# Layer zero's Mn and Mm projections as 64x64 tiles in the four quarters of the array

## The edit

Mn and Mm are each made with eight 64x64 products per group: each takes 64 rows of the array (one batch of a pair) and 64 of its columns, so that four of them, in two PSUM banks, name the four quarters of the array. The two fills of Mn (and of Mm) become one step. With it, a batch sits elsewhere in `mn` and `mm`: index i of the scores is batch `batch_of(i)`, by which v0 is read, and the state of layer zero is written to two pieces of token columns with a stride in place of one stretch; the signal that it is ready is given once, after the last pair, in place of once for each half. The orders of a group and of the prologue are written anew.

```diff
@@ -81,23 +81,21 @@
         return [("E", name, i)]
 
     o = [("SC", 0)]
-    o += H(0) + L(0) + p("V1", 0) + p("K3", 0) + nxt(("ST", 0)) + p("Q1", 0) + H(1) + p("V3", 0) + copied("V1", 0)
-    o += copied("K3", 0) + L(1) + copied("V3", 0) + S(1, 0) + S(1, 1) + S(1, 2) + S(1, 3) + X(1, 0) + p("Q1", 1) + p("V1", 1)
-    o += S(1, 4) + S(1, 5) + X(1, 1) + copied("V1", 1) + X(1, 2) + X(1, 3) + T(1, 0) + X(1, 4) + S(1, 6) + S(1, 7) + T(1, 1)
-    o += p("V3", 1) + nxt(("ST", 1)) + nxt(("ST", 2)) + A(1, 0) + X(1, 5) + X(1, 6) + A(1, 1) + X(1, 7) + copied("V3", 1)
-    o += T(1, 2) + T(1, 3) + nxt(("ST", 3)) + nxt(("MV", 0)) + p("K2", 0) + p("AT1", 0) + copied("AT1", 0) + f("V0", 0)
-    o += A(1, 2) + A(1, 3) + p("O1", 0) + copied("K2", 0) + H(2) + f("V0", 1) + nxt(("E", "V0", 1)) + p("AT1", 1) + L(2)
-    o += copied("AT1", 1) + nxt(("E", "V0", 0)) + p("K2", 1) + p("Q2", 0) + p("O1", 1) + copied("Q2", 0) + H(3) + p("V2", 0)
-    o += L(3) + S(2, 0) + S(2, 1) + S(2, 2) + S(2, 3) + copied("V2", 0) + X(2, 0) + X(2, 1) + f("Mn", 0) + p("Q2", 1)
-    o += p("K3", 1) + X(2, 2) + X(2, 3) + T(2, 0) + S(2, 4) + S(2, 5) + S(2, 6) + S(2, 7) + T(2, 1) + f("Mn", 1)
-    o += nxt(("E", "Mn", 1)) + X(2, 4) + f("Mm", 0) + f("Mm", 1) + p("V2", 1) + X(2, 5) + nxt(("E", "Mm", 1))
-    o += copied("V2", 1) + X(2, 6) + A(2, 0) + A(2, 1) + X(2, 7) + T(2, 2) + f("cT", 0) + f("cT", 1) + T(2, 3) + S(0, 0)
-    o += S(0, 1) + f("nT", 0) + f("nT", 1) + X(0, 0) + p("AT2", 0) + X(0, 1) + S(0, 2) + S(0, 3) + A(2, 2) + A(2, 3)
-    o += p("O2", 0) + X(0, 2) + X(0, 3) + f("xT", 0) + f("xT", 1) + T(0, 0) + T(0, 1) + S(0, 4) + S(0, 5) + T(0, 2) + T(0, 3)
-    o += S(0, 6) + S(0, 7) + X(0, 4) + p("AT2", 1) + f("K1", 0) + X(0, 5) + X(0, 6) + X(0, 7) + S(3, 0) + p("O2", 1)
-    o += X(3, 0) + A(0, 0) + A(0, 1) + nxt(("E", "K1", 0)) + A(0, 2) + A(0, 3) + T(0, 4) + T(0, 5) + T(0, 6) + T(0, 7)
-    o += T(3, 0) + p("XN", 0) + S(3, 1) + f("K1", 1) + X(3, 1) + p("XN", 1) + nxt(("E", "K1", 1)) + p("PV", 0) + T(3, 1)
-    o += A(0, 4) + A(0, 5) + copied("PV", 0) + A(0, 6) + A(0, 7) + p("PV", 1)
+    o += H(0) + nxt(("ST", 0)) + L(0) + p("V3", 0) + p("K3", 0) + nxt(("ST", 1)) + p("Q1", 0) + H(1) + p("V1", 0)
+    o += copied("K3", 0) + nxt(("ST", 2)) + L(1) + S(1, 0) + S(1, 1) + S(1, 2) + S(1, 3) + X(1, 0) + p("Q1", 1) + p("V1", 1)
+    o += X(1, 1) + X(1, 2) + S(1, 4) + S(1, 5) + copied("V1", 1) + X(1, 3) + T(1, 0) + S(1, 6) + S(1, 7) + X(1, 4) + T(1, 1)
+    o += X(1, 5) + X(1, 6) + p("V3", 1) + X(1, 7) + A(1, 0) + nxt(("ST", 3)) + A(1, 1) + T(1, 2) + nxt(("MV", 0)) + T(1, 3)
+    o += p("K2", 0) + p("AT1", 0) + copied("K2", 0) + A(1, 2) + A(1, 3) + p("O1", 0) + f("V0", 0) + H(2) + L(2) + p("AT1", 1)
+    o += p("K2", 1) + p("Q2", 0) + p("O1", 1) + H(3) + p("V2", 0) + L(3) + S(2, 0) + S(2, 1) + X(2, 0) + S(2, 2) + S(2, 3)
+    o += p("Q2", 1) + X(2, 1) + copied("Q2", 1) + X(2, 2) + p("K3", 1) + f("V0", 1) + X(2, 3) + T(2, 0) + S(2, 4) + S(2, 5)
+    o += T(2, 1) + f("xT", 0) + f("xT", 1) + X(2, 4) + S(2, 6) + S(2, 7) + X(2, 5) + p("V2", 1) + f("Mn", 0) + f("Mn", 1)
+    o += f("Mm", 0) + f("Mm", 1) + X(2, 6) + A(2, 0) + A(2, 1) + X(2, 7) + f("cT", 0) + f("cT", 1) + T(2, 2) + f("nT", 0)
+    o += f("nT", 1) + T(2, 3) + S(0, 0) + S(0, 1) + p("AT2", 0) + A(2, 2) + X(0, 0) + X(0, 1) + A(2, 3) + S(0, 2) + S(0, 3)
+    o += T(0, 0) + T(0, 1) + p("O2", 0) + X(0, 2) + p("AT2", 1) + X(0, 3) + copied("AT2", 1) + S(0, 4) + S(0, 5) + T(0, 2)
+    o += T(0, 3) + S(0, 6) + S(0, 7) + A(0, 0) + A(0, 1) + A(0, 2) + X(0, 4) + X(0, 5) + A(0, 3) + X(0, 6) + S(3, 0)
+    o += p("O2", 1) + X(0, 7) + T(0, 4) + T(0, 5) + T(0, 6) + T(0, 7) + X(3, 0) + p("XN", 0) + f("K1", 0) + S(3, 1) + T(3, 0)
+    o += A(0, 4) + A(0, 5) + A(0, 6) + X(3, 1) + A(0, 7) + p("PV", 0) + T(3, 1) + p("XN", 1) + f("K1", 1)
+    o += nxt(("E", "K1", 1)) + p("PV", 1)
     return o
 
 def front_order():
@@ -117,14 +115,14 @@
     def f(name, i):
         return [("P", name, i)]
 
-    o = p("MT") + [("ON", 0)] + p("GT") + [("WB", 0)] + p("MS") + [("ST", 0)] + [("ST", 1)] + [("ST", 2)] + [("ST", 3)]
-    o += [("MV", 0)] + f("xT", 0) + f("xT", 1) + f("cT", 0) + f("cT", 1) + [("NB", 0)] + p("Wq1", "W0T", "Wk1", "Wv1")
-    o += [("TG", 0)] + [("NM", 1)] + p("Wo1") + [("NM", 0)] + p("Wq2") + f("nT", 0) + f("nT", 1) + p("W0") + [("KB", 1)]
-    o += f("Mn", 0) + f("Mn", 1) + f("Mm", 0) + f("Mm", 1) + p("Wk2", "Wv2") + f("K1", 0) + p("VB1", "Wo3T") + [("S", 0, 0)]
-    o += [("S", 0, 1)] + [("X", 0, 0)] + [("X", 0, 1)] + [("S", 0, 2)] + [("S", 0, 3)] + [("X", 0, 2)] + f("V0", 0)
-    o += f("V0", 1) + [("X", 0, 3)] + [("T", 0, 0)] + [("T", 0, 1)] + [("S", 0, 4)] + [("S", 0, 5)] + [("T", 0, 2)]
-    o += [("T", 0, 3)] + [("X", 0, 4)] + [("X", 0, 5)] + [("S", 0, 6)] + [("S", 0, 7)] + p("Wo2") + [("X", 0, 6)]
-    o += [("A", 0, 0)] + [("A", 0, 1)] + [("KB", 2)] + [("A", 0, 2)] + [("A", 0, 3)] + [("X", 0, 7)] + p("M3", "VW3", "VB2")
+    o = [("WB", 0)] + p("MT", "MS") + [("ST", 0)] + [("ST", 1)] + p("W0T", "GT") + [("ST", 2)] + [("ST", 3)] + [("MV", 0)]
+    o += f("cT", 0) + f("cT", 1) + f("xT", 0) + f("xT", 1) + p("Wq1") + [("NB", 0)] + p("Wk1") + [("TG", 0)] + p("Wv1")
+    o += [("NM", 1)] + p("Wo1") + [("ON", 0)] + p("W0") + [("NM", 0)] + p("Wq2", "Wk2", "Wv2") + f("Mn", 0) + f("Mn", 1)
+    o += f("Mm", 0) + f("Mm", 1) + f("nT", 0) + f("nT", 1) + p("Wo3T", "Wo2") + [("S", 0, 0)] + [("S", 0, 1)] + [("KB", 1)]
+    o += [("S", 0, 2)] + [("S", 0, 3)] + f("V0", 0) + [("X", 0, 0)] + [("X", 0, 1)] + f("V0", 1) + [("X", 0, 2)]
+    o += [("X", 0, 3)] + [("T", 0, 0)] + [("T", 0, 1)] + [("S", 0, 4)] + [("S", 0, 5)] + [("T", 0, 2)] + [("T", 0, 3)]
+    o += [("S", 0, 6)] + [("S", 0, 7)] + [("X", 0, 4)] + [("A", 0, 0)] + [("X", 0, 5)] + [("X", 0, 6)] + [("X", 0, 7)]
+    o += [("A", 0, 1)] + [("KB", 2)] + p("M3", "VB1", "VW3") + f("K1", 0) + p("VB2") + [("A", 0, 2)] + [("A", 0, 3)]
     o += [("T", 0, 4)] + [("T", 0, 5)] + [("T", 0, 6)] + [("T", 0, 7)] + [("OB", 1)] + f("K1", 1) + [("A", 0, 4)]
     o += [("A", 0, 5)] + [("A", 0, 6)] + [("A", 0, 7)] + [("OB", 2)]
     return o
@@ -291,6 +289,10 @@
         def half_of(t, h):
 
             return t[:].rearrange("f k (p q c) -> f q k p c", p=NP, q=2)[:, h]
+
+        def batch_of(i):
+
+            return 4 * (i // 2 % 2) + 2 * (i % 2) + i // 4
 
         def by_pairs(o):
             return o[:].rearrange("f (k p c) -> f k p c", k=NK, p=NP)
@@ -463,7 +465,7 @@
 
             def proj_step(g, step, last):
                 _, name, i = step
-                if name in ("xT", "cT", "nT") and i:
+                if name in ("xT", "cT", "nT", "Mn", "Mm") and i:
                     return
                 used = {"O1": [("P", "AT1", i)], "O2": [("P", "AT2", i)], "PV": [("T", 3, i)]}.get(name, [])
                 if name in ("AT1", "AT2"):
@@ -473,7 +475,7 @@
                 if name == "K1":
                     used = fronts("nT") + ([("P", "Wk1", 0)] if g is None else [])
                 o, signal = start_fill(g, step, last, consumed=used, front=fronts("nT") if name in ("V1", "K2", "V2") and i == 0 else ())
-                if name in ("xT", "cT", "nT"):
+                if name in ("xT", "cT", "nT", "Mn", "Mm"):
                     o2, signal2 = start_fill(g, ("P", name, 1), last)
                 if g is None and i == 0 and name in ("xT", "cT", "V0"):
                     pe.wait_ge(group_loaded, 48)
@@ -489,8 +491,15 @@
                             pe.wait_ge(x_normed, 1)
                         else:
                             pe.wait_ge(normed, g + 2)
-                    for q in range(2):
-                        mm_ = pe.matmul(o[:, D * q:D * q + D], w0T[:, wi, :], src[:, 2 * i + q, :], start=True, stop=True)
+                    pe.sem_inc(pe_held, 1)
+                    for n in range(2):
+                        for c in range(2):
+                            for to, done, rows in ((o, signal, slice(0, C)), (o2, signal2, slice(C, 2 * C))):
+                                mm_ = pe.matmul(to[C * c:C * c + C, D * n:D * n + D], w0T[rows, wi, rows], src[rows, 2 * n + c, :],
+                                                start=True, stop=True)
+                                if n == 1 and c == 1:
+                                    mm_.then_inc(done, 1)
+                    return
                 elif name == "V0":
                     for q in range(2):
                         for s in range(2):
@@ -683,7 +692,7 @@
                         for s in range(2):
                             for q in range(2):
                                 t0 = D * (i % 2) + P * s + C * u
-                                mm_ = pe.matmul(o[C * q:C * q + C, cols], probsT[:, at + q, t0:t0 + C], v0[:, i, s, :],
+                                mm_ = pe.matmul(o[C * q:C * q + C, cols], probsT[:, at + q, t0:t0 + C], v0[:, batch_of(i), s, :],
                                                 start=s == 0, stop=s == 1)
                     if i % 2:
```

(9 more changed lines are left out.)

## The program it belongs to

```python
def _L0_xattn_ref(x_c, x_s, Wn, bn, Wm, bm, Wl, bl, Wo, bo):
    ...
    def _conv1x1(W, b, x):
        return jnp.einsum('oc,bct->bot', W, x) + b[None, :, None]
    Mn = _conv1x1(Wn, bn, _inorm(x_c))
    Mm = _conv1x1(Wm, bm, _inorm(x_s))
    A = jax.nn.softmax(jnp.einsum('bct,bcs->bts', Mn, Mm), axis=-1)
    Ml = _conv1x1(Wl, bl, x_s)
    Mo = jnp.einsum('bcs,bts->bct', Ml, A)
    return _conv1x1(Wo, bo, Mo) + x_c
...
x = _L0_xattn_ref(x, ctx_2048, ...)
x = _L1_xattn_ref(x, ctx_2048, mask_BxS2_bf1, ...)   # 16 heads of 16, layer norm of the context
x = _L2_xattn_ref(x, ctx_2048, mask_BxS2_bf1, ...)   # the same with other weights
x = _L3_xattn_ref(x, ctx_2048, ...)                  # one head of 256, residual
```

## The kernel as it stood

| | before |
|---|---|
| median of 3 runs | 654.77 us (653.04 to 654.82) |
| the profiled execution | 653.5 us, span 651.7 us |
| TensorE matmul (PE) busy | 624.0 us, 96% |
| TensorE weight load (PEld) busy | 570.8 us, 88% |
| VectorE (DVE) busy | 484.4 us, 74% |
| ScalarE (ACT) busy | 490.0 us, 75% |
| chain of waits that ended last, by engine | PE 87%, ACT 6%, DVE 3%, DMA 2%, issue 1% |
| mean granted TensorE clock | 0.995 |

### One profiled run, no edit

One profiled execution on the slowest core, in us unless ns is written; L12 is line 12 of the kernel. 1 busy time (PEld: TensorE's weight loads), 2 busy tenths in 40 slices (PEclk: granted clock), 3 DMA queues, 4 the chain that ended last, 5 costly groups with the idle time before them and its releaser, 6 DMA issues.

```text
span 651.7 us, 21937 instructions
## 1 busy us (share of the span) xinstructions
PE 624.0 (96%) x8899; PEld 570.8 (88%) x8899; DVE 484.4 (74%) x1069; ACT 490.0 (75%) x945; POOL 121.2 (19%) x136
## 2 busy tenths in 40 slices
PE   1899999999999999999999999999999999999996
PEld 1788999989998999989999899999999899998885
DVE  5676878676975978768786778769687687867475
ACT  1898778876885959867788768859598577886682
POOL 3602330106001070103401060010701024000000
PEclk9899999999999999999999999999999999999999
DMA  5420000210020000210002100200002100000000
GB/s 157 141 70 2 3 3 2 70 35 2 1 71 33 3 1 2 70 34 2 2 2 70 34 1 2 71 33 2 2 2 70 34 2 1 3 2 34 2 3 33
DMA packets 18484, 18.07 MB, mean 28 GB/s; under 512 B 1828, under 2 KB 18340, under 8 KB 18404
## 3 DMA queue, kind: packets, MB, share of 16 engines
q1 hardware_dynamic: 18024, 16.55, 7.9%
q0 software_dynamic: 320, 0.26, 0.2%
q10 hardware_dynamic: 60, 0.01, 0.0%
HBM read 12.63 MB, written 4.19 MB: 26 GB/s over the span
## 4 chain that ended last, share of the span: by engine, by line
PE 87%; ACT 6%; DVE 3%; DMA 2%; issue 1%; SPq 1%; DVEq 0%; ACTq 0%
PE psum L392 12%; PE psum L394 11%; PE psum L393 11%; PE psum L617 10%; PE psum L693 9%; PE psum L637 8%; PE psum L686 4%; PE psum L493 4%; PE psum L605 4%; PE psum L514 2%; PE psum L526 2%; PE psum L627 2%; PE psum L497 2%; PE psum L458 2%; DMA kbd<-in_L_xattn_Wo_dram 1%; PE psum L460 1%
## 5 line engine op out<-in xcount | busy, mean ns | idle before, releaser
L1018 DVE TENSOR_TENSOR shifted<-psum,negmax 128x512 f32<-128x512 f32 x128 | 88.5, 692 | 10.3 <-ACT work L816 5.2
L816 ACT ACTIVATE work<-shifted 128x512 f32<-128x512 f32 x128 | 77.6, 634 | 19.4 <-DVE shifted L1018 19.0
L1014 DVE TENSOR_REDUCE negmax<-psum 128x8 f32<-128x512 f32 x128 | 87.4, 683 | 4.3 <-PE psum L617 4.1
L833 ACT ACTIVATE work<-psum,group_mask 128x512 f32<-128x512 f32 x128 | 80.0, 694 | 1.7 <-PE psum L637 1.5
L777 ACT ACTIVATE work<-psum,const 128x512 f32<-128x512 f32 x64 | 40.5, 685 | 43.3 <-PE psum L394 43.3
L617 PE MATMUL psum<-kbd,work 64*128 64x128 f32 x1024 | 67.9, 279 | 0.7 <-issue 0.4
L637 PE MATMUL psum<-const,work 64*128 64x64 f32 x1536 | 65.3, 225 | 2.4 <-ACT work L816 1.2
L617 PEld LDWEIGHTS psum<-kbd,work 64*128 64x128 f32 x1024 | 61.2, 187 | 6.0 <-issue 3.3
L693 PEld LDWEIGHTS psum<-v,work 128*64 128x64 f32 x2048 | 62.4, 138 | 4.3 <-issue 0.3
L693 PE MATMUL psum<-v,work 128*64 128x34 f32 x2048 | 66.1, 225 | 0.0
L637 PEld LDWEIGHTS psum<-const,work 64*128 64x128 f32 x1536 | 57.0, 139 | 9.0 <-issue 7.0
(11 more groups left out here) (185 smaller groups left out, 1705.2 us busy)
## 6 DMA issues: line engine op xcount, KB each, us to landing
x_raw<-in_x_dram SPq DMA_DIRECT2D x8, 512.0 KB, 4.0
c_raw<-in_ctx_dram SPq DMA_DIRECT2D x8, 512.0 KB, 4.8
out_dram<-attn SPq DMA_DIRECT2D x16, 256.0 KB, 2.1
mrow_u<-in_mask_dram SPq DMA_DIRECT2D x8, 64.0 KB, 4.4
kbd<-in_L_xattn_Wq_dram SPq DMA_DIRECT2D x2, 256.0 KB, 7.0
kbd<-in_L_xattn_Wk_dram SPq DMA_DIRECT2D x2, 256.0 KB, 7.2
kbd<-in_L_xattn_Wv_dram SPq DMA_DIRECT2D x2, 256.0 KB, 7.3
kbd<-in_L_xattn_Wo_dram SPq DMA_DIRECT2D x2, 256.0 KB, 7.9
```

The lines of the kernel that those rows point to most:

```text
L816: act.activation(e, shifted[:, i % 2, :].rearrange("t (c k) -> t c k", c=NK), ACT.Exp).then_inc(exps, 1)
L833: act.activation(probsT[:, at, :], o[:], ACT.Copy, scale=group_mask[:, i:i + 1]).then_inc(free, 1)
L1014: dve.tensor_reduce(negmax[:, i % 2, :], sv, AX_X, ALU.max, negate=True).then_inc(rowmax, 1)
L1018: dve.tensor_tensor(shifted[:, i % 2, :].rearrange("t (j k) -> t j k", k=C), sv, negmax[:, i % 2, :].unsqueeze(2).broadcast_to([P, NJ, C]) ...
```

## On the chip

Change in run time: -1.7%.

The changed kernel takes 643.19 us (median of 4 runs, 642.63 to 643.45), the kernel before 654.59 us on the same chip: a ratio of 0.9828, 95% interval 0.9816 to 0.9840. The difference of the medians is 11.4 us.

A forecast was written before the change was run, and what follows sets the result against it. TensorE, busy 74.70 of 75 us, was taken as the bound; 8 x 1.7 = 13.6 us saved, about 2 us given back, written as 654.8 - 11.8 = 643 us, with 637 to 651 in 8 of 10 cases.

The forecast's parts named there:

- The main cause: Mn and Mm: four quarter tiles run at once, an instruction starting every 54 ns, a group needing 1.73 us instead of 3.45.
- The bound: TensorE, busy 74.70 of 75 us, bounds the kernel; time taken off it shortens the kernel if VectorE and ScalarE keep up.
- The saving: Mn and Mm on TensorE: 1.7 us off each of seven loop groups and the prologue, 8 x 1.7 = 13.6 us.
- what was given back for changes of shape and pace: About 2 us of the saving returned for changes of tile shape and for pace above 54 ns.
- one group's worth: Prologue: 1.7 us saved as in a loop group; its low clock could give a little more, waiting for data nothing.
- nothing for the order: New orders of group and prologue: no gain or loss counted, since TensorE idles only 0.3 us in 75.
- strongest rival: Quarters run only two at a time (3.45 us), bursts and later state signal add 0.6 us wait a group: 660 us; slower 0.06.
- The state's later signal: Layer zero's state, signalled later: covered by the projections that stand ahead of Q1.

## Review

### Why the prediction was right, and where its steps were off

The prediction was 643 us in 637 to 651; the kernel takes 643.2 us. The time and the main mechanism held. One reason given in it did not hold, one term of the sum was too small, and that the total still came within 0.2 us is luck.

**The main cause: four 64x64 tiles work in the array at once.** Forecast from rows that showed two at once in either direction, none with four. It is shown by a kernel that kept the new orders and the same number of 64-column products but spread each over all 128 rows, zeros in the unused half, so that only two tiles fit side by side: 654.75 us, against 643.19 for the change and 654.6 for the kernel before. Mn and Mm took 3.50 us of TensorE in a group there, 1.88 in the changed kernel and 3.28 before. In the kernel with four quarters, four instructions start within 0.03 us and the next four 0.22 us later; in the one with tall tiles two do. Weights of 64 columns, the batch numbers, the single state signal and the orders are all in that kernel too, and without four at once they gave nothing.

**The bound.** The prediction held that what is taken off TensorE shortens the kernel, as long as VectorE and ScalarE keep up. It does in the main: in the loop a group became 1.3 us shorter (76.14 to 74.85 us), with TensorE busy in 74.6 of 75 us as before. But VectorE does not keep up everywhere. With the orders of the changed kernel and the old products, a group took 76.11 us, 3.55 of them for Mn and Mm; with the quarter tiles it took 74.85, 1.88 of them for Mn and Mm. So 1.67 us were taken off and 1.3 arrived. 0.2 us of the rest is a wait: TensorE now reaches layer zero's first scores before VectorE has copied cT out of the two banks that they need.

**The terms of the sum.** The saving was put at 1.7 us a group, from 3.45 down to 1.73. Within the new order it is 3.55 down to 1.88, so 1.67: that term was right, though both of its ends are 0.1 to 0.15 too low (the new instructions come every 59 ns and not every 54). Against the kernel before it reads 3.28 down to 1.88, because in the old order half of Mn and all of Mm stood in front of cheaper products, which started before they were through; the rest of that group was dearer by as much, as both orders give 76.1 us with the old products. The mis-sized term is what was given back for changes of shape and pace: 2 us in all, 0.25 a group, where the group lost 0.4. Of that 0.2 is the wait for cT, 0.1 the entry into the new tile shape (a start distance of 0.21 us in place of 0.12), and 0.1 lies in smaller shifts. So the loop gave 9.3 us where 7 x 1.47 = 10.3 were forecast. The sum has a slip as well, 13.6 less 2 is 11.6 and not 11.8, which would have given 643.2.

The rest of the 11.4 us, 2.1, lies outside the loop, where one group's worth, 1.5, was counted; that this is too much by about what the loop is short of is the luck. This part is not settled. The profiled executions of the kernel before and the changed one differ by 1.1 us in front of the loop, those of the changed kernel and of the new orders with the old products by 1.3 (the loop begins at 73.45 and at 74.77 us), at the full granted clock in both. But the first group moves by 4 us from one execution to another (in the five profiled executions with the new orders the loop's first step, the transposes of AT1's first half, began between 73.45 and 77.4 us), and the granted clock differs there: 0.57 from 30 to 40 us in the one with 77.4 us. The executions of the kernel before had a mean granted clock of 0.992 to 0.998, those of the changed kernel 0.999 to 1.000, so some of the 11.4 us may be the clock's and not the tiles'. It is not the bulk: the kernel with tall tiles took 653.3 to 655.1 us in its four executions at a mean clock of 1.000.

**The step that failed: "nothing for the order".** The prediction gave nothing for the new order, as TensorE was idle for only 0.3 us in 75 and an order could hardly gain. As a term of its own that held: the new orders with the old products gave 654.57 us, a ratio of 1.0008 (0.9994 to 1.0021). As a reason it did not. With the quarter tiles in the old orders the kernel took 658.5 us when Mn's two fills were joined at the later place, which is slower than before the change, and 649.1 us at the earlier place. So the choice of order decides whether the tiles bring 11.4 us, 5.4 us, or cost 4. In the slower of the two TensorE waited 1.36 us a group for a PSUM bank, because two copies of Mn stood together on ScalarE (1.26 us) in front of an exponential that VectorE needed; in the other that wait was gone, and it waited 0.43 us for a copy of Q2 behind the same two copies. TensorE's idle time before the change, 0.3 us in 75, says how little an order can gain for the old work. It says nothing of how much an order can lose once the work comes in larger lumps. The prediction had this risk in its strongest rival, at 0.6 us of wait a group, but tied it to tiles that ran only two at a time; it needs no such condition.

The Trainium skill, page "TensorEngine Tiling (Array Packing)", section "PSUM Bottleneck", warns that tiling speeds up TensorE but not the copies out of PSUM, which may then become the limit. The traces agree in kind: ScalarE and VectorE are busy for 57 to 59 of 75 us in every variant, and are not the limit on average, but a burst of two copies of 0.63 us each is enough to hold TensorE for 0.43 or 1.36 us.

**The state's later signal** (once for a group in place of once for each half) was forecast as covered by the projections that stand ahead of Q1. In the changed kernel TensorE waits 0.9 us in the whole run for the state's split (0.8 before), and not in each group. That held.

### What to carry to other kernels

- A block-diagonal weight of two equal 64x64 blocks spends half of the array on zeros. Where TensorE is the bound, the blocks as separate 64x64 tiles in the four quarters halve its time for 256 fp32 columns (3.55 to 1.88 us a group here in one order, 3.28 to 1.88 across two); the same count of products in two tall tiles gives nothing.
- A faster producer needs its own place in the order: look at which copies it puts side by side on the engine that empties PSUM, and at which later step needs what now stands behind them. Test a change of tiles and a change of order apart and together, as neither alone told what the pair does: 658.5 or 649.1 us, and 654.6 us, but 643.2 us.
- To price a change, compare it with a kernel in the same order, start by start. Here that showed 1.67 us saved and 1.3 kept, and a wait of 0.2 us that the busy share (74.6 of 75 us) hid.
- An experiment that only changes the order of issue is no proof of what runs at once. Take the place away in which the thing could run.

### What the runs showed of the hardware

The order of issue between quarters hardly matters. With the eight products of Mn given out as four for the upper rows and then four for the lower, or left columns and then right, four instructions were under way in the first 0.22 us all the same, Mn and Mm took 1.94 us in place of 1.88, and the kernel 643.18 and 643.31 us. With the source's order kept, the later half of a step must have begun beside the earlier. The trace bears it out: with the upper rows given out first, the signal tied in the source to their last product, the eighth of Mn's sixteen instructions, came with the fourteenth to start. Whether the compiler or TensorE brought them together is open: the profile shows the starts, not the order of the program. The Trainium skill, page "TensorE: Matmul & The Clock Gate", Part 3, "What overlaps and what doesn't", says that matmuls start and end strictly in the program's order, without reordering. If the instructions stand in the program as in the source, this case disagrees with it.

Fp32 instructions with 256 columns come at 59 ns each in 64x64 tiles with four at once, at 109 ns in 128x64 tiles with two (3.50 us for 32), and at 216 ns in the old 128x128 ones. A round of four, of two or of one takes about the same time in the three shapes, 0.22 to 0.24 us, and the number side by side decides.
